# First edge pass of a graph network: gathers that add their rows to loaded edge attributes

### Which function is being tuned?

```python
m = node_feats[src] + edge_feats                  # (200000, 64): gathered rows plus edge_attr_64
seg_max = jax.ops.segment_max(m, dst, num_segments=N)
ex = jnp.exp(m - seg_max[dst])
denom = jax.ops.segment_sum(ex, dst, num_segments=N)
a = ex / jnp.maximum(denom[dst], 1e-38)
agg = jax.ops.segment_sum(m * a, dst, num_segments=N)
out = jax.nn.relu(agg @ W.T + b) + node_feats
```

### Which lines change?

In SOFT the attributes are loaded straight into the gather buffer, in four buffers where there were two. GpSimd waits for them to land, and its eight gathers add their rows to what the buffer holds. TensorE turns the sums by four transposes in place of eight matmuls and no longer waits for the attributes itself.

```diff
@@ attr_load (SyncE)
-                s_col.done(sp, p, i, u, back=U if p in PNA else 2)
+                s_col.done(sp, p, i, u, back=2 if p == STAT else U)
...
-                        to = attr[:, u % 2, 0:2 * J * F].rearrange("p (j h c) -> p j h c", j=J, h=2)[:, :, h, :]
+                        to = gat1[:, u, :].rearrange("p (j h c) -> p j h c", j=J, h=2)[:, :, h, :]
@@ rows (GpSimd)
                 s_idx.done(g, p, i, u)
-                s_col.done(g, p, i, u, back=U)
+                if p == SOFT:
+                    s_att.done(g, p, i, u)
+                else:
+                    s_col.done(g, p, i, u, back=U)
...
                         g.indirect_dma_start(out=to, out_offset=None, in_=table,
-                                             in_offset=bass.IndirectOffsetOnAxis(ap=idx, axis=0))\
+                                             in_offset=bass.IndirectOffsetOnAxis(ap=idx, axis=0),
+                                             compute_op=ALU.add if p == SOFT else ALU.bypass)\
                          .then_inc(s_gat.sems[u], 16)
@@ columns (TensorE)
-                if p == SOFT:
-                    s_att.done(pe, p, i, u)
...
                         if p == SOFT:
-                            mm(to, attr[:, u % 2, j * P:(j + 1) * P], ident[:, :], start=True, stop=False, skip_group_check=True)
+                            last = nc.tensor.transpose(to, gat1[:, u, j * P:(j + 1) * P], ident[:, :])
+                            continue
```

### What does the profiler show before the change?

How to read it: one execution, slowest core, us unless ns; L and a number is a source line. 1 busy time by engine, 2 the same in 40 slices (tenths; PEclk the granted TensorE clock), 3 DMA queues, 4 the chain that set the end, 5 groups by cost and what they waited for, 6 DMA issues and landing times. The chain is left out here.

```text
span 11072.9 us, 137809 instructions
## 1 busy us (share of the span) xinstructions
PE 6563.3 (59%) x43017; PEld 5594.1 (51%) x43115; DVE 5762.7 (52%) x8056; ACT 3173.7 (29%) x4896; POOL 6978.9 (63%) x6971
## 2 busy tenths in 40 slices
PE   3666666558888766666653333555555555555553
PEld 3555555457788644555531113545555445455553
DVE  3555555689941655555557764333333433333335
ACT  1333333237700101111027761222222222222221
POOL 4777777625500477777754444777777657777774
PEclk9888888769989788888875555777776767777666
DMA  7666666514446477777765542444444334444442
GB/s 126 196 190 194 190 194 191 151 76 186 189 187 269 138 237 238 236 234 236 237 196 186 186 156 64 126 125 122 126 126 123 97 92 126 126 123 126 125 124 70
DMA packets 1298131, 1783.26 MB, mean 161 GB/s; under 512 B 618170, under 2 KB 793069, under 8 KB 1288347
## 3 DMA queue, kind: packets, MB, share of 16 engines
q1 hardware_dynamic: 815543, 882.53, 24.8%
q10 hardware_dynamic: 269696, 616.64, 15.1%
q0 software_dynamic: 212704, 281.43, 11.5%
HBM read 921.96 MB, written 857.87 MB: 161 GB/s over the span
## 5 line engine op out<-in xcount | busy, mean ns | idle before, releaser
L598 POOL DMA_INDIRECT arena<-table_d,idx_src x3136 | 2959.0, 944 | 1176.2 <-issue 955.1
L742 PE MATMUL pn<-work,wblk 128*128 128x128 f32 x3136 | 965.3, 407 | 1692.3 <-DMA arena<-table_d,idx_src 1692.3
L598 POOL DMA_INDIRECT arena<-in_x_dram,idx_src x1568 | 1525.4, 973 | 584.7 <-issue 477.2
L598 POOL DMA_INDIRECT arena<-tsrc_d,idx_src x1568 | 1479.5, 944 | 478.0 <-issue 478.0
L1272 DVE TENSOR_SCALAR idx_src<-src_all 128x8 int32 (+1 forms) x784 | 144.3, 185 | 3111.8 <-PE pn L743 2387.1
L742 PEld LDWEIGHTS pn<-work,wblk 128*128 128x128 f32 x3136 | 760.5, 298 | 1776.9 <-DMA arena<-table_d,idx_src 933.8
L743 PE MATMUL pn<-ident,arena 128*128 128x128 f32 x4704 | 1306.7, 375 | 0.0
L1031 ACT ACTIVATE arena<-pn 128x512 f32<-128x512 f32 x1470 | 795.9, 594 | 1287.1 <-PE pn L774 1180.6
L743 PEld LDWEIGHTS pn<-ident,arena 128*128 128x128 f32 x4704 | 1104.7, 288 | 0.0
L732 PE MATMUL pn<-work,weT 128*128 128x512 f32 x784 | 557.6, 801 | 661.1 <-DMA arena<-tsrc_d,idx_src 629.8
L1317 DVE TENSOR_TENSOR_SCAN work<-keep,work,pn 128x512 f32<-128x512 bf16 x588 | 753.1, 1281 | 275.7 <-PE ph L755 203.3
(11 more groups left out here) (347 smaller groups left out, 13752.8 us busy)
## 6 DMA issues: line engine op xcount, KB each, us to landing
runs_d<-arena ACTq DMA_DIRECT2D x588, 768.0 KB
adj_d<-feat SPq DMA_DIRECT2D x37, 3136.0 KB, 10.8
feat<-adj_d SPq DMA_DIRECT2D x37, 3136.0 KB, 11.0
seed_d<-nothing SPq DMA_DIRECT2D x392, 256.0 KB
arena<-seed_d SPq DMA_DIRECT2D x392, 256.0 KB, 5.3
attr<-in_edge_attr_dram SPq DMA_DIRECT2D x392, 256.0 KB
feat<-total_d SPq DMA_DIRECT2D x196, 512.0 KB
keep<-keep_d SPq DMA_DIRECT2D x588, 128.0 KB
```

Of the source, the lines that this page charges most:

```text
L598: g.indirect_dma_start(out=to, out_offset=None, in_=table, in_offset=bass.IndirectOffsetOnAxis(ap=idx, axis=0))\
L742: mm(to, wblk[:, PNA.index(p), j, :], feat_to[u], start=True, stop=False, skip_group_check=True)
```

### How fast was the old version?

| | before |
|---|---|
| median of 3 runs | 11065.39 us (11060.81 to 11067.83) |
| profiled execution | 11074.66 us, span 11072.9 us |
| busy, whole span | GpSimd 63%, TensorE 59%, VectorE 52%, ScalarE 29% |
| gathers of the first pass start | from 110.1 us to 2114.9 us |
| TensorE's granted clock, 1100 to 2115 us | 0.83 |

### What was expected?

The prediction took GpSimd's gathers to set the pace of the first edge pass, with TensorE's removed matmuls off the path. It summed 11065 + 500 - 15 = 11550 us, range 11060 to 12500 us.

### Did it help?

Run time went up by 8.7%.

| | before | after |
|---|---|---|
| median of 8 runs each | 11056.51 us (11044.03 to 11067.83) | 12021.53 us (11986.52 to 12028.99) |
| profiled execution | 11074.66 us, span 11072.9 us | 12025.55 us, span 12023.8 us |
| gathers of the first pass start | from 110.1 to 2114.9 us | from 146.7 to 3058.3 us |

The change makes the kernel slower by 965 us: the ratio to the kernel before is 1.0869, 95% interval 1.0857 to 1.0881.

What follows compares the result with a forecast made beforehand.

Steps and rivals of the forecast that it cites:

- GpSimd bounds the pass, and the matmuls taken from TensorE give nothing: First edge pass: gathers and issue gaps, 2002.6 us, set the pace; removing 421.0 us of matmuls gives about 1.5 us once.
- The add costs a third more issue time, +0.32 us a gather, +500 us: First-pass gathers: estimated 0.32 us more on each of 1568, between no extra and a second gather's 0.97 us (+1526 us).
- A saving of 15 us in the sum: The -15 in the forecast's total; the text names only about 1.5 us saved once, in the last block.
- The transfer is heavier but not the bound: DMA queues in the first pass: gathers' 14.2% share doubles, all queues go from 63.3% to 77.5%, not the bound.
- Stalls for attributes, under 60 us, mostly hidden: GpSimd in the first pass waits for attribute loads: under a microsecond a block, under 60 us in all, mostly hidden.
- The way to the other side, adding gathers that cost what plain ones cost: First pass: issue cost unchanged, attributes always there first, kernel ends at 11067 us; a result within 0.2% got chance 0.30.

Runs made afterwards that it cites:

- the kernel with four shapes: The changed kernel with first-pass gathers in four shapes: adding 128 rows x 64, adding 64 x 64, plain 64 x 64, adding 128 x 32 floats; 11736.56 us, one run.

### Why the direction was right and the size fell short

What happened: issuing a gather that adds takes GpSimd 1544 ns where a plain one takes 944 (medians), and GpSimd's issuing sets the pace of the first edge pass. Over 1568 gathers the mean extra of 0.58 us is 910 us of the 965 measured (11056.51 to 12021.53 us). Another 34 us is idle time ahead of the gathers, 618.4 us where it was 584.7, nearly all at the start. With the add taken out of the changed kernel and all the rest of the change kept, it took 11081.9 us; with the add alone put into the old kernel, 11959.07 us.

- **GpSimd bounds the pass, and the matmuls taken from TensorE give nothing: right.** The attribute matmuls had been 421.0 us of TensorE's time and the matmuls of the gathered rows 395.7. After the change TensorE does 784 transposes in 218.0 us for those 816.7 us, and it only waits longer for the gathers, 1648.8 us in place of 619.9. The kernel with the eight matmuls still in it and adding gathers was no slower than the one with four transposes (11959.07 against 12021.53 us), and with plain gathers the four transposes brought no gain over the kernel before (11081.9 against 11057.61 us). The forecast spoke of 1568 attribute matmuls; those are records of the trace. The kernel has 784, each with two records, and the 421.0 us is their time all the same.
- **The add costs a third more issue time, +0.32 us a gather, +500 us: the step that was mis-sized.** The mechanism was the forecast one. The term measured 0.58 us a gather and 910 us. The forecast had only two bounds, nothing and a whole second gather (0.97 us), and no row between them; the truth lay at 60% of the upper one. That puts the total at 12021.53 us against a predicted 11550. It is within the range of 11060 to 12500, but that range runs from no cost at all to nearly the whole second gather, so that it held says little about the third.
- **A saving of 15 us in the sum: without a source, and it did not come.** The forecast's text named about 1.5 us once for the matmuls saved, and its sum had no term for stalls. Everything but the add together cost 24 us (11057.61 to 11081.9 us).
- **The transfer is heavier but not the bound: right, by the share and by an experiment.** A gather's DMA engine time went from 2.9 to 6.0 us, the doubling that was assumed. The forecast share of 77.5% was not reached, since it took the old pace; it is 56.8% at the new one. Halving the bytes of an adding gather moved its issue by 10 ns. The Trainium skill, in "Collectives: The Full Stack", section "The bandwidth ceiling: the fold count and why AG ≠ RS ≠ AR", says of a reduction by DMA that an add needs two source reads and hence two read descriptors for each chunk. The doubled engine time here is in line with that. It does not account for the packets, 144 where there were 32, nor for the bytes counted, which stayed 33 KB a gather; no run here looks at the descriptors themselves.
- **Stalls for attributes, under 60 us, mostly hidden: right in total, wrong in place.** No block after the first waited. That also holds at the old pace: with plain gathers behind the same waits, the trace has one such wait. What the forecast did not name was the start. SyncE issues the first attribute load at 142 us, behind the weight copies and the masks, so the first gather moved from 110.1 to 146.7 us. With plain gathers behind the same waits the kernel took 24 us more than the kernel before, and its last gather started 15 us later. The add alone, without the new wait, starts its last gather at 3012.7 us, the changed kernel at 3058.3; 36.8 of these 46 us are the start (109.9 to 146.7 us) and 8.5 are longer gathers.
- **The way to the other side, adding gathers that cost what plain ones cost: it did not happen.** Had it, the time would have been the 11081.9 us of the kernel with plain gathers, 1.0025 of before, and not the 11067 us forecast for that case, which left out the late start as well.

### What carries over to other kernels?

Before folding an add into an indirect gather, look at which engine sets the pace. If it is GpSimd's issuing, the add is paid there on every gather (0.6 us each here), and what it saves on TensorE is worth nothing. At 128 rows the price hardly changed when the rows were half as wide, and at 64 rows four fifths of it were still there. From these two steps one may expect that fewer and fuller adding gathers cost less in all; no gather of more than 128 rows or fewer than 64 was tried. And where one engine's first work comes to depend on a queue that serves setup loads first, price the late start apart from the steady state: here every steady wait was hidden and only the first one showed, as a first gather 37 us late.

### What did the runs show of the hardware?

- A plain gather of 64 rows takes GpSimd as long as one of 128 rows: 940 and 944 ns (medians).
- A plain gather of 128 rows of 256 B makes 32 packets; with the add it makes 144.
- VectorE's one-hot comparison is two instructions, 0.67 and 0.35 us. A gather that starts in its first half microsecond is longer, by up to half a microsecond; one that was already running when it started is not. In the kernel before (timeline: start, duration, line; L1371 is its first instruction):

```profile
1099.96 0.67 DVE L1371 TENSOR_TENSOR pos<-dlo,feat 128x1024 bf16<-128x1024 bf16 x1
1100.15 1.29 POOL L598 DMA_INDIRECT arena<-in_x_dram,idx_src  x1 [0.30 <-issue]
...
1112.98 0.94 POOL L598 DMA_INDIRECT arena<-in_x_dram,idx_src  x1 [0.30 <-issue]
1113.51 0.67 DVE L1371 TENSOR_TENSOR pos<-dlo,feat 128x1024 bf16<-128x1024 bf16 x1
```

  The first gather starts 0.19 us into a comparison and takes 1.29 us. The second has run for 0.53 us when the next comparison starts and takes the usual 0.94. In the kernel with four shapes (L1383 is the same instruction):

```profile
1001.50 0.67 DVE L1383 TENSOR_TENSOR pos<-dlo,feat 128x1024 bf16<-128x1024 bf16 x1
1001.60 1.98 POOL L604 DMA_INDIRECT arena<-in_x_dram,idx_src  x1 [0.30 <-issue]
...
1008.68 1.54 POOL L604 DMA_INDIRECT arena<-in_x_dram,idx_src  x1 [0.30 <-issue]
...
1028.74 2.08 POOL L604 DMA_INDIRECT arena<-in_x_dram,idx_src  x1 [0.30 <-issue]
1028.74 0.67 DVE L1383 TENSOR_TENSOR pos<-dlo,feat 128x1024 bf16<-128x1024 bf16 x1
```

  The two gathers that start with the comparison or just behind its start took 1.98 and 2.08 us, the undisturbed one of the same line 1.54. Over nearly the whole first pass of the changed kernel (150 to 3040 us), 189 gathers were running when a comparison started, and none took over 0.02 us more than the median. The four that started within 0.2 us of a comparison's start took 1.90 to 2.09 us. The comparison reads two tiles from SBUF. The Trainium skill, in "SBUF — State Buffer", section "Who interferes with whom", says that a VectorE instruction with two SBUF inputs contends with a GpSimd instruction that reads SBUF. This trace agrees as far as the times go; no run here took the comparison away. It bears on the mean only, 1553 ns after the change with a median of 1544, and 973 ns before it with a median of 944.
- TensorE's mean granted clock between 1100 and 2115 us was 0.83 of full speed before and 0.70 after, where TensorE was busy for 684.9 and 443.5 of the 1015 us. The four transposes of a block took 433 ns each after the change and 361 ns with plain gathers (granted clock 0.79 in that stretch). This cost nothing that the trace shows: none of GpSimd's idle time ahead of the gathers after the change is put down to TensorE.
